# Loads at the four stage seams of a perceiver layer go into buffers that are already dead, one unused folding is dropped, and eight weight pieces of the last stage are rounded as four pairs

## The chip, the cores and the metric

One NeuronCore of one Trainium2 chip runs the whole kernel. The time is the device time of one execution in microseconds (us). The engines are PE (TensorE, matmuls and transposes), DVE (VectorE), ACT (ScalarE), POOL (GpSimd) and SP (SyncE, which here only issues DMA transfers and waits).

## The reference

One perceiver layer on x of shape (32, 32, 1024), that is 1024 rows of 1024, and a context of 32 x 257 x 256. Cut to what the stages compute:

```python
# 1, 2, 3: cross attention with folded weights
q_big  = einsum(hidden_q @ Wq.T, w_kc_q);  q_r = einsum(q_big, W_qr)
kv_rope = kv_c * cos + rotate_half(kv_c) * sin;  k_r = einsum(kv_rope, W_kr)
attn = softmax(q_r @ k_r);  ctx_lat = einsum(attn @ kv_rope, w_kc_kv)
x = x + ctx_lat.reshape(b, s, H * K) @ Wo.T
# 3, 4: self attention, its four weights rounded to -1, 0, 1 times their mean magnitude
x = x + bitlinear(softmax(Q @ K.T / 8) @ V, wo)       # over layernorm(x)
# 5: feed forward; activations and weights in blocks of 32 with a shared exponent
gate = mx_linear(x, w_gate);  up = mx_linear(x, w_up)  # over layernorm(x)
x = x + mx_linear(silu(gate) * up, w_down)
```

## The kernel before, in words

Every engine has its instruction stream written out by hand, and semaphores (class `Signal`) order them. The work is cut into five stages, each a block at whose end all engines meet; nothing of the next stage is issued before that.

1. `fold_and_query`: folded query weights, queries, and the rounding of 24 of 32 pieces of `w_down`, two at a time (`pair`).
2. `cross_attention`: 32 batch elements in 8 turns of 4 (`Fori` loops). At the end of a turn PE folds the queries of the next (`fold_queries`, 64 matmuls) and ACT copies them out (`folded_queries`, 16 copies); the eighth turn folds a ninth set that nobody reads. Beside it ACT and DVE round the gate and up weights. After the last turn SP loads the last four heads of Wo into the 64 KB per partition tensor `big`, and ACT stores the latents of the last turn (line 1040).
3. `cross_out`: for each of 8 row tiles of 128, PE multiplies the latents (`lat`, two buffers, loaded from DRAM) with Wo in `big` (line 1415, 64 fp32 matmuls of 512 columns in the trace), DVE adds x, normalizes and quantizes, PE transposes. DVE also makes the four ternary matrices of stage 4, 32 strips of 128 rows, and ACT stores them. When the last product is done, SP loads three of them into `big` (lines 1264 to 1268) and then stores the last x1 tile.
4. `self_attention`: 8 row tiles, software-pipelined; the fourth ternary matrix comes at its start. The last row tile ends in a chain of DVE, PE and ACT work and a store of `x3` to DRAM (line 1630).
5. `feed_forward`. First half: 64 steps, 8 groups of 512 columns (m) times 8 row tiles (t). A step is 16 matmuls on PE (line 2138, 8 gate and 8 up), a silu on ACT (line 2030), on DVE the product with up (line 2081) and six quantizing instructions (`mx_units`, lines 257 to 274), a scaling on POOL (line 283) and a copy on ACT (`place`, line 2021). PE works into four pairs of PSUM banks, so it may start step n once DVE has made the product of step n - 4. After step 3 of each m DVE rounds one of the last eight pieces of `w_down` (`piece`). Gate and up weights of group m are loaded into one of two buffers when group m - 2 is done. Second half: 8 row tiles of the down product (line 2167).

Buffers `x3`, `gu` and `shared` of stage 5 are tensors of their own; `big` is closed at the end of stage 4.

Of the kernel before, what the change touches and what calls it, by code (L numbers as in the profile page):

```python
# [25 lines left out]
P = 128  # L26
# [67 lines left out]
class CrossInputs:  # L94


    def __init__(self, nc, es, stack, sb):
        self.wkr = sb(stack, "wkr", [P, H // 2, DC])
# [12 lines left out]
    def load(self, eng, a, part):  # L111

        if part == 0:
            for dst, name in ((self.end, "end"), (self.wkr, "wkr_t"), (self.sin, "sin"),
                              (self.cos, "cos")):
                eng.dma_start(dst[:], a[name]).then_inc(self.fixed_in.sem, 16)
        elif part == 1:
            eng.dma_start(self.kckv[:], a["kckv_t"]).then_inc(self.fixed_in.sem, 16)
        else:
# [3 lines left out]
                          .rearrange("m p j i -> p m j i")).then_inc(self.w_in[u].sem, 16)  # L123

# [161 lines left out]
def perceiver_layer(nc, a, phases=99):  # L286
    es = ExitStack()
    with es:
# [8 lines left out]
        identb = sb(es, "identb", [P, P], BF16)  # L297
        early = es.enter_context(ExitStack())
        ident = sb(early, "ident", [P, P])
# [15 lines left out]
        big = sb(early, "big", [P, H, D])  # L315
        wo_in = Signal(nc, es, "wo_in", 16)
        tern_in = Signal(nc, es, "tern_in", 48)

        cross = ExitStack()
        with cross:  # L320
            first = CrossInputs(nc, es, cross, sb)
# [5 lines left out]
        if phases >= 3:  # L327
            rest = ExitStack()
            with rest:
# [3 lines left out]
                          big, wo_in, tern_in)  # L333
                if phases >= 4:
                    self_attention(nc, es, a, sb, psum, banks, ident, identb, wmean, power, x1_d, x2_d, x3_d,
                                   ternary_d, xq_t, xs, big, tern_in)
        early.close()
        if phases >= 5:
            feed_forward(nc, es, a, sb, banks, identb, x2_d, x3_d, gate_up_q, down_q)
# [378 lines left out]
def cross_attention(nc, es, a, sb, psum, banks, ident, queries_d, end_d, latent_d, gate_up_q, wo,  # L718
# [15 lines left out]
    with st:  # L734
# [57 lines left out]
        with nc.Block() as block:  # L792
            @block.sync
            def _(sp):
# [33 lines left out]
                with sp.Fori(0, TURNS) as turn:  # L828
# [12 lines left out]
                    for u in range(U):  # L841
                        load_keys(U * turn + u + 4, u % 2)
                        for k in AROUND[u]:
                            send_around(U * turn + k + 2)

                            if k < 2:
# [6 lines left out]
                                .then_inc(q_stored.sem, 16)  # L853
                for k in (2, 3):
# [188 lines left out]
            def _(act):  # L1043
# [10 lines left out]
                def steps(turn, first):  # L1054
                    for u in range(U):
# [23 lines left out]
                with act.Fori(1, TURNS) as turn:  # L1079
                    steps(turn, False)  # L1080
                turned_weights(act, B - 1)
# [68 lines left out]
            def _(pe):  # L1150
# [11 lines left out]
                def steps(turn, first):  # L1162
                    for u in range(U):
# [13 lines left out]
                        if u == U - 1:  # L1177
# [5 lines left out]
                with pe.Fori(1, TURNS) as turn:  # L1183
                    steps(turn, False)
                mix(pe, B - 1, U - 1, B + 1)
                make_latents(pe, TURNS - 1)
def cross_out(nc, es, a, sb, banks, identb, wmean, power, latent_d, x1_d, ternary_d, xq_t, xs,
              wo, wo_in, tern_in):
# [4 lines left out]
    with st:  # L1193
        lat = sb(st, "lat3", [P, 2, H, P])
# [42 lines left out]
        with nc.Block() as block:  # L1237
            @block.sync
            def _(sp):
                for u in range(2):  # L1240
                    x1_stored[u].open(sp)
                sp.dma_start(gains[:, :, :], a["gains"][:, 0:3, :]).then_inc(fixed_in.sem, 16)
                for u in range(2):
                    sp.dma_start(lat[:, u, :, :], latent_d[u]).then_inc(lat_in[u].sem, 16)
                    sp.dma_start(x[:, u, :], x_v[u]).then_inc(x_in[u].sem, 16)

                def tile(t, u, load):

                    if load:
                        sp.wait_ge(out_done.sem, out_done.at(t + 1))  # L1250
                        sp.dma_start(lat[:, u, :, :], latent_d[t + 2]).then_inc(lat_in[u].sem, 16)
# [10 lines left out]
                sp.wait_ge(out_done.sem, out_done.at(NT))  # L1262
# [3 lines left out]
                for m in (1, 0, 2):  # L1266
# [62 lines left out]
            def _(dve):  # L1329
                order = Order(dve_order)  # L1330
                x1_ready.open(dve)
                dve.wait_ge(fixed_in.sem, fixed_in.at(1))
# [19 lines left out]
                with dve.Fori(0, NT // 2) as i:  # L1352
                    order.start(2 * per * i)
                    for u in range(2):
# [34 lines left out]
                        dve.wait_ge(hn_ready.sem, hn_ready.at(t + 1))  # L1389
                        for m in range(3):  # L1390
# [13 lines left out]
            def _(pe):  # L1404
                out_done.open(pe)
                turned.open(pe)
                pe.wait_ge(wo_in.sem, wo_in.at(10))

                def product(u, i, t):
                    pe.wait_ge(lat_in[u].sem, lat_in[u].at(i + 1))  # L1410

                    pe.wait_ge(x1_ready.sem, x1_ready.at(t - 1))
                    for hf in range(2):
                        for h in range(H):
                            ins = pe.matmul(banks[2 * u + hf], lat[:, u, h, :],  # L1415
# [15 lines left out]
                product(0, 0, 0)  # L1431
# [5 lines left out]
                product(1, NT // 2 - 1, NT - 1)  # L1437
# [4 lines left out]
def self_attention(nc, es, a, sb, psum, banks, ident, identb, wmean, power, x1_d, x2_d, x3_d, ternary_d,  # L1442
                   xq_t, xs, big, tern_in):
# [6 lines left out]
    with st:  # L1450
# [4 lines left out]
        v_sb = sb(st, "v_sb", [P, 2, D])  # L1455
# [80 lines left out]
        with nc.Block() as block:  # L1536
            @block.sync
            def _(sp):
# [4 lines left out]
                with sp.Fori(0, NT) as t:  # L1543
# [683 lines left out]
```

## Time and the profile before

| | |
|---|---|
| median of 3 runs | 1690.1 us (1687.82 to 1691.9) |
| the profiled execution: its time, its span | 1691.49 us, 1689.7 us |
| PE busy in the span | 1406.5 us (83%) |
| DVE busy | 1283.0 us (76%) |
| ACT busy | 660.6 us (39%) |
| POOL busy | 120.1 us (7%) |
| DMA read and written | 195.66 and 58.75 MB |

Times in the rows below are counted from the start of the span. The profiled execution lies 1.4 us above the median, and its time is 1.8 us more than its span. Stages 3, 4 and 5 begin at about 746.6, 1015.4 and 1265.6 us, where SP issues their first loads.

### The profile page before, as it was taken

How to read it: one execution, taken by the hardware profiler on the slowest of the kernel's cores; microseconds unless marked ns; L12 is line 12 of the kernel's file. 1: busy time of each engine (PE TensorE's matmuls, PEld its weight loads, DVE VectorE, ACT ScalarE, POOL GpSimd, SP SyncE). 2: the span in 40 equal slices, each digit the busy share in tenths (PEclk: the TensorE clock that was granted, in tenths of full speed). 3: DMA queues.
4: the chain of work that ended last, by engine and by line, in shares of the span. 5: the costliest groups of instructions: out<-in, count | busy, mean ns of one | idle time of the engine just before them, and what ended most of it. 6: DMA issues, size and time to landing. Idle time of an engine off the chain costs nothing. (4 is left out here: it accounts for less than half of the span.)

```text
span 1689.7 us, 23822 instructions
## 1 busy us (share of the span) xinstructions
PE 1406.5 (83%) x6792; PEld 838.4 (50%) x6792; DVE 1283.0 (76%) x2303; ACT 660.6 (39%) x1302; POOL 120.1 (7%) x184
## 2 busy tenths in 40 slices
PE   5999768887887887859999957989837998896998
PEld 5766345565565564634444424555523443344554
DVE  5999589999999999933888882788755999996111
ACT  2333455666656666620222223555511222222000
POOL 1010000000000000000000000000001332232000
PEclk8999888998999998979999978999958999997999
DMA  8999554554554554554363552111116522200111
GB/s 300 337 404 412 185 170 158 166 196 145 178 199 142 180 198 140 183 222 169 125 226 147 197 201 75 50 39 62 37 52 229 180 99 80 106 0 25 50 62 62
DMA packets 113853, 261.50 MB, mean 155 GB/s; under 512 B 10448, under 2 KB 39024, under 8 KB 111120
## 3 DMA queue, kind: packets, MB, share of 16 engines
q1 hardware_dynamic: 89616, 186.48, 31.7%
q10 hardware_dynamic: 24192, 74.46, 11.7%
q8 instruction: 23, 0.38, 0.1%
q14 instruction: 22, 0.18, 0.0%
HBM read 195.66 MB, written 58.75 MB: 151 GB/s over the span
## 5 line engine op out<-in xcount | busy, mean ns | idle before, releaser
L2138 PE MATMUL psum<-gu,x 128*128 128x512 bf16 x1024 | 236.4, 396 | 34.3 <-DVE silu L2081 20.3
L1415 PE MATMUL psum<-big,lat 128*128 128x512 f32 x512 | 223.8, 598 | 16.3 <-DMA lat<-latent_d 16.3
L2138 PEld LDWEIGHTS psum<-gu,x 128*128 x1024 | 103.7, 101 | 166.8 <-issue 56.0
L1132 PE MATMUL psum<-at_t,kr 128*128 128x512 f32 x256 | 136.6, 683 | 43.2 <-ACT at_t L1017 43.2
L1415 PEld LDWEIGHTS psum<-big,lat 128*128 128x128 f32 x512 | 97.7, 192 | 137.2 <-issue 137.2
L1113 PE MATMUL psum<-kr_t,qs 128*128 128x257 f32 x512 | 117.6, 382 | 7.2 <-ACT qs L977 4.8
L2021 ACT ACTIVATE mid<-mq 128x512 bf16 (+1 forms) x64 | 40.3, 630 | 191.1 <-POOL mq L283 191.1
L693 PE MATMUL psum<-big 128*128 128x512 f32 x256 | 112.5, 595 | 0.0
L2167 PE MATMUL psum<-down,shared 128*128 128x512 bf16 x512 | 111.1, 379 | 0.2
L1113 PEld LDWEIGHTS psum<-kr_t,qs 128*128 128x128 f32 x512 | 95.4, 190 | 30.2 <-issue 12.3
L1132 PEld LDWEIGHTS psum<-at_t,kr 128*128 128x128 f32 x256 | 52.7, 216 | 108.2 <-issue 102.0
L1789 PE MATMUL psum<-big,xq_t 128*128 128x512 bf16 x384 | 96.4, 405 | 9.0 <-ACTq L66 5.8
L142 POOL TENSOR_TENSOR sd<-ve,power 128x1 f32<-128x1 f32 x40 | 28.4, 709 | 1038.9 <-DVE ve L1370 747.9
L1144 PE MATMUL psum<-cx,kckv 128*128 128x128 f32 x512 | 67.6, 300 | 26.7 <-ACT cx L1026 26.7
L2111 DVE TENSOR_TENSOR x<-psum,x 128x512 f32<-128x512 f32 x16 | 10.3, 687 | 103.5 <-PE psum L2167 103.5
L1144 PEld LDWEIGHTS psum<-cx,kckv 128*128 128x128 f32 x512 | 66.1, 214 | 33.3 <-issue 31.7
L2167 PEld LDWEIGHTS psum<-down,shared 128*128 128x128 bf16 x512 | 49.8, 98 | 60.2 <-ACT shared L2048 0.7
L997 ACT ACTIVATE at<-psum,nmax 128x257 f32<-128x257 f32 x128 | 59.3, 487 | 43.3 <-DVE nmax L955 43.3
L693 PEld LDWEIGHTS psum<-big 128*128 128x128 f32 x256 | 47.7, 190 | 55.5 <-issue 55.5
L1092 PE MATMUL psum<-qg,wkr 64*128 64x128 f32 x576 | 54.7, 341 | 22.9 <-ACT qs L977 9.5
L1314 ACT ACTIVATE xq<-xn 128x1024 bf16<-128x1024 f32 x24 | 25.4, 1057 | 109.1 <-DVE xn L248 109.1
L283 POOL TENSOR_TENSOR mq<-v,bmax 128x512 bf16<-128x512 fp8e4 x64 | 67.0, 1047 | 0.0
(186 smaller groups left out, 2546.7 us busy)
## 6 DMA issues: line engine op xcount, KB each, us to landing
w<-in_gate_up SPq DMA_DIRECT2D x18, 1024.0 KB, 5.6
rows<-in_bit_w ACTq DMA_DIRECT2D x32, 512.0 KB, 7.3
big<-in_gate_up SPq DMA_DIRECT2D x16, 1024.0 KB, 8.8
gate_up_q<-q SPq DMA_DIRECT2D x32, 512.0 KB, 3.4
raw<-in_bit_w ACTq DMA_DIRECT2D x32, 512.0 KB, 6.0
gu<-gate_up_q SPq DMA_DIRECT2D x16, 1024.0 KB, 6.6
w<-in_down SPq DMA_DIRECT2D x12, 1024.0 KB, 10.3
kv<-in_ctx SPq DMA_DIRECT2D x36, 256.0 KB, 3.4
```

The costliest lines, as they stand in the source:

```text
L283: return eng.tensor_tensor(out=q, in0=v8, in1=scale.to_broadcast(list(q.shape)), op=ALU.mult)
L693: ins = pe.matmul(banks[n % 4], fold[:, j, m * P:(m + 1) * P], hq_t[:, j, hf * 512:(hf + 1) * 512], start=j == 0, stop=j == DT - 1)
L997: act.activation(at[:, v, t, :], banks[t][:, 0:L], ACT.Exp, bias=nmax[:, v, t:t + 1], accum_out=esum[:, v, t:t + 1])\
L1092: ins = pe.matmul(banks[4 + h % 4][:, cc * P:(cc + 1) * P], wkr[rows, h // 2, cc * P:(cc + 1) * P], qg[rows, h // 2, :], start=True, stop= ...
L1113: ins = pe.matmul(banks[t][:, 0:L], qs[:, u, cc, t * P:(t + 1) * P], kr_t[:, u % 2, cc, :], start=cc == 0, stop=cc == CH - 1)
L1132: ins = pe.matmul(banks[6 + cc][:, :], kr[:, u, j, cc * P:(cc + 1) * P], at_t[:, j, :], start=j == 0, stop=j == NC - 1)
L1144: ins = pe.matmul(banks[4 + f % 2][:, s * P:(s + 1) * P], kckv[:, 4 * f + s, cc, :], cx[:, cc, 4 * f + s, :], start=cc == 0, stop=cc == CH ...
L1415: ins = pe.matmul(banks[2 * u + hf], lat[:, u, h, :], wo[:, h, hf * 512:(hf + 1) * 512], start=h == 0, stop=h == H - 1)
L1789: ins = pe.matmul(banks[hf], xq_t[:, m, c, bass.ds(t * P, P)], tern[:, m, c, half(hf)], start=c == 0, stop=c == DT - 1)
L2021: act.activation(mid[:, t, bass.ds(m * IC, IC)], mq[:, t % 2, :], ACT.Copy)\
L2138: ins = pe.matmul(banks[2 * s + half], x3[:, t, c, :], gu[:, v, half:2 * PPC:2, c * P:(c + 1) * P], start=c == 0, stop=c == JL - 1)
L2167: ins = pe.matmul(banks[4 + 2 * u + hf], mt[:, u, j, :], down[:, 16 * hf:16 * (hf + 1), j, :], start=j == 0, stop=j == BLK - 1)
```

## The change

**End of stage 2.** `wkr`, the weights of the folding, becomes a view of a tensor `shared` that outlives the stage. The eighth turn is written out after the loop, without the ninth folding on PE and ACT. `wkr` is then dead, and SP loads the latents of the first turn into it, ahead of the last heads of Wo. Stage 3 begins its product with these; its other loads are issued in another order.

```diff
+                sp.wait_ge(lat_stored.sem, lat_stored.at(1))
+                sp.dma_start(first.wkr.rearrange("p h c -> p (h c)"),
+                             latent_d[0].rearrange("p h t -> p (h t)")).then_inc(wo_in.sem, 16)
                 for k in (2, 3):
...
                         if u == U - 1:
                             magnitude(act, turn + 1, 0)
-                            folded_queries(act, turn + 1)
+                            if not last:
+                                folded_queries(act, turn + 1)
...
+                sp.dma_start(x[:, 0, :], x_v[0]).then_inc(x_in[0].sem, 16)
+                sp.dma_start(lat[1], latent_d[1]).then_inc(lat_in[1].sem, 16)
+                sp.dma_start(x[:, 1, :], x_v[1]).then_inc(x_in[1].sem, 16)
                 sp.dma_start(gains[:, :, :], a["gains"][:, 0:3, :]).then_inc(fixed_in.sem, 16)
...
-                pe.wait_ge(wo_in.sem, wo_in.at(10))
+                pe.wait_ge(wo_in.sem, wo_in.at(11))
```

**End of stage 3.** The last product runs over heads in groups of four, both column halves per head, and a group's part of `big` takes a ternary matrix as soon as the group is done.

```diff
-                sp.wait_ge(out_done.sem, out_done.at(NT))
...
-                for m in (1, 0, 2):
+                for k, m in enumerate((1, 0, 2)):
+
+                    sp.wait_ge(wo_in.sem, wo_in.at(12 + k))
...
+                for k, group in enumerate((1, 0, 2, 3)):
+
+                    for h in range(4 * group, 4 * group + 4):
+                        for hf in range(2):
...
+                    if k < 3:
+                        ins.then_inc(wo_in.sem, 16)
```

**End of stage 4.** `big` lives to the end; stage 5's `gu`, `x3` and `shared` are views of it (`FeedInputs`). Once the last projection has read the ternary matrices, SP loads the gate and up weights of group 0 and the first four `x3` tiles; stage 5 then starts with tiles 4 to 7, and PE waits for them at t = 3 where it waited at t = 1.

```diff
+                sp.wait_ge(projected.sem, projected.at(6 * NT))
+                for hf in range(2):
+                    early_in.load_half(sp, 0, hf)
+                sp.wait_ge(x3_stored.sem, x3_stored.at(4))
+                early_in.load_tiles(sp, 0, slice(0, 4))
+                sp.wait_ge(x2_ready.sem, x2_ready.at(NT))
+                sp.dma_start(x2_v[NT - 1], x2[:, :]).then_inc(x2_stored.sem, 16)
```

**Stage 5, first half.** The eight pieces are four pairs. ACT takes their magnitudes (lines 2068 to 2075 of after), DVE does the rest in three parts: at t = 4 and t = 6 of an even group and t = 0 of the odd group behind it. SP waits for the third part before it loads the next pair.

```diff
-                    if m > 1:
-                        sp.wait_ge(w_rounded.sem, w_rounded.at(m - 1))
-                        load_raw(m)
+                    if m % 2 and m < 2 * PAIRS - 1:
+
+                        sp.wait_ge(w_rounded.sem, w_rounded.at(m // 2 + 1))
+                        load_pair(m // 2 + 1)
...
+                        if t == 3 and pair is not None:
+                            magnitude(pair)
...
-                        if s == 3:
-                            piece(k, k % 2)
-                    order.counted(per)
-                order.start(STEPS // 8 * per)
+                        if k % 2 == 0 and s == 4:
+                            shift_pair(k // 2)
+                        if k % 2 == 0 and s == 6:
+                            round_pair(k // 2)
+                        if k % 2 == 1 and s == 0:
+                            clamp_pair(k // 2)
```

What stands on ACT at the end of stage 2, before (the loop body's last rows, then what follows the loop; `qs` are folded queries, `at` the attention weights, `cx` first the mixed context and then the latents):

```order
L977 ACTIVATE qs<-psum 128x2x4x32
L1004 ISA
L1006 ACTIVATE at<-at,rsum 128x256 x4
L1079 REGISTER_ALU
L1079 COMPARE_AND_BRANCH
L1017 ACTIVATE at_t<-psum 128x512 x2
L1026 ACTIVATE cx<-psum,end_t 128x16x32 x2
L1036 ACTIVATE cx<-psum 128x512 x4
L1040 DMA latent_d<-cx 128x2048
```

and after, where the turn is straight code:

```order
L1059 ACTIVATE cx<-psum,end_t 128x16x32 x2
L1021 ACTIVATE c<-w 128x2048
L1039 ACTIVATE at<-at,rsum 128x256 x4
L1050 ACTIVATE at_t<-psum 128x512 x2
L1059 ACTIVATE cx<-psum,end_t 128x16x32 x2
L1069 ACTIVATE cx<-psum 128x512 x4
```

The division of `at` now follows the magnitudes `c` (line 988 before, 1021 after) at once; the 16 copies of `qs` ahead of it are gone.

What SP issues from the first load of stage 5 on, before:

```order
L1947 DMA x<-x_d 128x1024
L1952 DMA gu<-gate_up_q 128x4x1024 x2
L1958 DMA x<-x_d 128x7x1024
L1962 DMA shared<-in_down 128x1024 x2
L1952 DMA gu<-gate_up_q 128x4x1024 x2
L1979 DMA down<-down_q 128x6x1024
L1952 DMA gu<-gate_up_q 128x4x1024 x2
L1962 DMA shared<-in_down 128x1024
L1979 DMA down<-down_q 128x6x1024
```

and after (the first five rows stand at the end of stage 4; line 142 loads gate and up weights, 148 `x3` tiles, 2005 a pair):

```order
L142 DMA big<-gate_up_q 128x4x1024 x2
L148 DMA big<-x_d 128x4x1024
L1609 DMA x_d<-x 128x1024
L1587 UNCONDITIONAL_BRANCH
L1996 UNCONDITIONAL_BRANCH
L148 DMA big<-x_d 128x4x1024
L2005 DMA big<-in_down 128x2x1024
L142 DMA big<-gate_up_q 128x4x1024 x2
L2005 DMA big<-in_down 128x2x1024
L2023 DMA down<-down_q 128x6x1024
L142 DMA big<-gate_up_q 128x4x1024 x2
L2023 DMA down<-down_q 128x6x1024
```

Group 0's weights and four tiles moved across the seam; the second L2005 and everything under it now stand behind the wait for the first pair's third part.

## Rows read from the trace of the kernel before

**Rows 1.** Windows: busy of PE, PEld, DVE, ACT, POOL, granted clock, DMA share, GB/s

```profile
800.00:900.00 100.00, 100.00 (x297) 46.35 (x296) 87.77 (x162) 24.70 (x27) 5.69 (x6) 1.00 0.45 164
1400.00:1500.00 100.00, 89.22 (x392) 39.23 (x390) 92.85 (x215) 26.77 (x48) 29.76 (x48) 0.95 0.23 79
1600.00:1690.00 90.00, 85.11 (x463) 44.87 (x460) 13.08 (x20) 8.03 (x8) 0.00 (x0) 0.99 0.16 58
```

**Rows 2.** The chain that ended last, stage 5: start, us, what

```profile
1267.00 13.69 DMA x<-x_d
...
1305.61 0.70 DVE bmax L257
...
1308.67 0.70 DVE bmax L257
...
1337.70 0.70 DVE silu L2081
...
1535.01 0.70 DVE silu L2081
```

**Rows 3.** Timeline, end of stage 2: start, us, engine, line, [idle before <-releaser]

```profile
715.54 1.91 ACT L988 ACTIVATE c<-w 128x2048 bf16<-128x2048 bf16 x1 [1.95 <-DVE q L934]
717.36 5.84 ACT L977 ACTIVATE qs<-psum 128x256 f32<-128x256 f32 x16
723.07 1.71 ACT L1006 ACTIVATE at<-at,rsum 128x256 f32<-128x256 f32 x4
731.88 1.16 SPq L857 DMA_DIRECT2D big<-in_wo_t  x2
742.13 0.35 ACTq L1040 DMA_DIRECT2D latent_d<-cx  x1
746.57 0.34 SPq L1242 DMA_DIRECT2D gains<-in_gains  x1
757.78 32.39 PE L1415 MATMUL psum<-big,lat 128*128 128x512 f32 x69 [16.32 <-DMA lat<-latent_d]
```

**Rows 4.** Window as in rows 1, while the last heads of Wo load

```profile
732.25:739.25 7.00, 6.22 (x49) 5.39 (x48) 0.00 (x0) 1.88 (x3) 0.00 (x0) 1.00 0.99 358
```

**Rows 5.** DMA issues 729 to 745 us: KB each, median us to landing

```profile
latent_d<-cx ACTq DMA_DIRECT2D x1, 1024.0 KB, 3.9
```

**Rows 6.** Timeline, seam of stages 3 and 4

```profile
1012.25 2.83 ACT L1318 ACTIVATE xq_t<-psum 128x1024 bf16<-128x1024 bf16 x3
...
1015.36 3.51 POOL L1553 MEMSET diag<- 128x4096 f32 x1 [17.92 <-POOLq L1237]
...
1019.19 5.14 PE L1789 MATMUL psum<-big,xq_t 128*128 128x512 bf16 x16 [5.76 <-ACTq L66]
```

**Rows 7.** Timeline, start of stage 5

```profile
1265.60 0.33 SPq L1947 DMA_DIRECT2D x<-x_d  x1
...
1271.80 5.14 PE L2138 MATMUL psum<-gu,x 128*128 128x512 bf16 x16 [9.86 <-DMA gu<-gate_up_q]
...
1277.05 0.69 DVE L2081 TENSOR_TENSOR silu<-silu,psum 128x512 f32<-128x512 f32 x1 [16.27 <-PE psum L2138]
```

**Rows 8.** Timeline of DVE in stage 1, one pair of `w_down` pieces

```profile
70.02 0.69 DVE L189 TENSOR_TENSOR most<-c 128x1024 bf16<-128x1024 bf16 x1
...
73.88 2.29 DVE L522 SCALAR_TENSOR_TENSOR w<-c,w 128x2048 f32<-128x2048 bf16 x1
...
78.53 1.23 DVE L531 TENSOR_TENSOR q<-q,top 128x2048 bf16<-128x2048 bf16 x1
...
80.94 1.22 DVE L179 TENSOR_SCALAR c<-w 128x2048 uint16<-128x2048 uint16 x1
```

**Rows 9.** Timeline of a step in stage 5

```profile
1312.89 0.58 ACT L2030 ACTIVATE silu<-psum 128x512 f32<-128x512 f32 x1
...
1314.03 0.68 DVE L2081 TENSOR_TENSOR silu<-silu,psum 128x512 f32<-128x512 f32 x1
```

**Rows 10.** Timeline of PE in stage 5

```profile
1437.37 27.80 PE L2138 MATMUL psum<-gu,x 128*128 128x512 bf16 x128 [3.39 <-DVE silu L2081]
1470.26 30.76 PE L2138 MATMUL psum<-gu,x 128*128 128x512 bf16 x128 [5.09 <-DVE silu L2081]
```

More of the change, by code:

```diff
@@ L1052, in _, with steps @@
                 turned_kr(act, 0, 0)
-                def steps(turn, first):
+                def steps(turn, first, last=False):
                     for u in range(U):
@@ L1078, in _ @@
                 steps(0, True)
-                with act.Fori(1, TURNS) as turn:
+                with act.Fori(1, TURNS - 1) as turn:
                     steps(turn, False)
+                steps(TURNS - 1, False, True)
                 turned_weights(act, B - 1)
@@ L1160, in _, with steps @@
                 turn_kr(pe, 0, 0)
-                def steps(turn, first):
+                def steps(turn, first, last=False):
                     for u in range(U):
@@ L1176, in steps @@
                                 make_latents(pe, turn - 1)
-                        if u == U - 1:
+                        if u == U - 1 and not last:
                             pe.wait_ge(mixed_out.sem, mixed_out.at(CH * b))
@@ L1182, in _ @@
                 steps(0, True)
-                with pe.Fori(1, TURNS) as turn:
+                with pe.Fori(1, TURNS - 1) as turn:
                     steps(turn, False)
+                steps(TURNS - 1, False, True)
                 mix(pe, B - 1, U - 1, B + 1)
@@ L1913, in sig @@
             return Signal(nc, es, "p5_" + name, unit, ahead)
[L1915 to L1917 removed]
+        x3_in, gate_in, up_in = early_in.x3_in, early_in.gate_in, early_in.up_in
         down_in = sig("down_in", 16)
@@ L2065, in piece, with round_pair @@
+                def round_pair(k):
+                    pair = down[:, DNE + 2 * k:DNE + 2 * k + 2, :, :]
                     dve.wait_ge(order.sem, order.so_far())
-                    block_scales(dve, order, amax[:, :], p2[:, :], low_e[:, :], top[:, :], low[:, :])
-                    shift(dve, order, w[:, v, :, :], c, over_first(low_e[:, :], BLK), w[:, v, :, :],
-                          order)
+                    dve.scalar_tensor_tensor(out=w, in0=c, scalar=W_SHIFT, in1=w, op0=ALU.mult,
+                                             op1=ALU.add).then_inc(order.sem, order.one())
@@ L2069, in piece @@
                     dve.wait_ge(order.sem, order.so_far())
-                    rounded(dve, order, w[:, v, :, :], c, down[:, DNE + k, :, :],
-                            over_first(top[:, :], BLK), over_first(low[:, :], BLK), w_rounded)
-                    dve.wait_ge(w_rounded.sem, w_rounded.at(k + 1))
-                per = 8 * 5 + 1 + 5 + 4 + 2 + 2
+                    dve.scalar_tensor_tensor(out=pair, in0=c, scalar=-W_SHIFT, in1=w, op0=ALU.mult,
+                                             op1=ALU.add).then_inc(order.sem, order.one())
@@ new lines, in clamp_pair @@
+                def clamp_pair(k):
+                    pair = down[:, DNE + 2 * k:DNE + 2 * k + 2, :, :]
+                    dve.wait_ge(order.sem, order.so_far())
+                    dve.tensor_tensor(out=pair, in0=pair, in1=over_middle(top, BLK), op=ALU.min)\
+                        .then_inc(order.sem, order.one())
+                    dve.wait_ge(order.sem, order.so_far())
+                    dve.tensor_tensor(out=pair, in0=pair, in1=over_middle(low, BLK), op=ALU.max)\
+                        .then_inc(w_rounded.sem, 1)
@@ L2075, in _ @@
                 for k in range(STEPS // 8):
-                    order.start(k * per)
                     for s in range(8):
```

159 lines of the change are left out of this document (89 added, 70 removed).

## The prediction

> **What bounds the kernel now.** I read the windows first. They show three different limits: in stage 3 PE is busy without a gap (100.00 of 100 us) while DVE has room; in the first half of stage 5 DVE is the fuller engine and PE idles a tenth of the time; at the end PE works alone [rows 1]. So a microsecond of DVE work is worth nothing in stage 3 and a microsecond in stage 5, and time taken from a seam ahead of either is worth its full length, as long as the first work behind the seam was what waited.
>
> The chain of waits gives the pulse of stage 5. Two steps start 3.06 us apart (1305.61 and 1308.67; I use 3.07, since the six periods below fit it), and from 1337.70 to 1535.01 lie six groups of eight steps, 32.88 us each [rows 2]. Eight steps are 24.56 us, so the rounding of a piece costs 8.33 us of DVE in each group. The product at 1535.01 is step 60; four steps on, at 1547.3, DVE has finished step 63. What follows, to the end of the span, is the tail of PE and is not touched.
>
> Then the seams, in the timeline. At the end of stage 2 ACT takes the magnitudes for a weight pair (715.54 to 717.45), copies the ninth folding (717.36 to 723.20) and only then divides the attention weights (723.07), on which PE waits; the latents are stored at 742.13, stage 3 issues its loads at 746.57 and PE starts at 757.78, having waited for a load of latents that stood behind 1.5 MB of gains [rows 3]. At the seam of stages 3 and 4 ACT is at work until 1015.08, POOL's memset of `diag` runs 1015.36 to 1018.87, and PE starts at 1019.19, released by ACT, which itself waits for that memset [rows 6]. At the start of stage 5 the loads go out at 1265.60, PE starts at 1271.80 when gate weights are there, and DVE's first product is at 1277.05, 5.25 us later [rows 7]; PE's second step then waits for seven tiles of `x3`, the 13.69 us of DMA in the chain [rows 2].
>
> **The change, part by part.**
>
> *End of stage 2.* Without the folding the division follows the magnitudes at 717.4 in place of 723.07: 5.7 us earlier. Everything to the store of the latents hangs on it, so the store is issued at 736.5 (its landing takes 3.9 us in the quiet case [rows 5]). DVE's own end of the stage, just before SP's loads of Wo at 731.88, does not move, so SP now has one 1 MB load of latents and two of Wo under way when the store comes. The rate there is 358 GB/s, and the 2.5 MB of a store and two loads are through at 739.25 [rows 4]; a third load alone would make it 742.2. At 737.5, when the latents' store begins to move, 1.7 MB of the loads are left. If both queues share the rate, the store's 1.05 MB are through after 2.1 MB, at 743.4, and all of it at 745.1. Stage 3 begins half a microsecond after the store has landed, at 744, and PE can start when latents and Wo are there: 745.3. Against 757.78 that is 12.5 us. Bounds: a store as quick as in [rows 5] and loads that it does not slow, PE at 743.5, gain 14.3; a rate a fifth lower, since reads and a write now mix, PE at 748, gain 9.8.
>
> The Trainium skill, "DMA: Bandwidth & Descriptors", section "Queues, rings and completion order", says that a DMA engine takes turns between the queues it has work for, a packet at a time. By this the store gets its half and the gain is the 12.5; were it first in, first out over both queues, the store would land near 745.7 and the gain would be 11.3. No row here tells the two apart.
>
> x, gains and the raw strips of the ternary matrices come later relative to PE than before, but DVE needs x only after the first product, some 30 us, and the product is what bounds the stage [rows 1]. Nothing of the 12.5 is lost there.
>
> *End of stage 3.* 0 us. The same 64 matmuls in another order end at the same time. The three ternary matrices land earlier, but what ends this stage is ACT's last copy, and what starts the next is POOL's memset [rows 6]; neither waits for DMA. If these covers were gone the early load would be worth up to 3.8 us (1019.19 against 1015.36); a loss could come only from the matrices' 6 MB beside the last raw strips, which DVE needs some 20 us after they are issued. I take 0, bounds -1 and +1.
>
> *End of stage 4.* The tail of DVE, PE, ACT and the last store are as before, so SP stands at 1265.6 again. The new loads (3 MB) go out some 40 us earlier, when the last projection is done, and are hidden. PE starts at 1266.0 instead of 1271.8. Its first step is at the low clock, 5.25 us to the first product: 1271.3. The second to fifth follow at PE's pace, 3.47 us (27.80 for eight steps at full clock [rows 10]), since tiles 4 to 7 (1 MB) land before PE gets to t = 3, 12 us in.
>
> *Pairs.* In stage 1 the same instructions on the same shapes stand in the trace: after the magnitudes, maxima, scales and clamp from below take 3.86 us (70.02 to 73.88), the two shifts 4.65 (to 78.53), the two bounds 2.41 (to 80.94) [rows 8], 10.9 in all. Two pieces cost 16.7. So 5.7 us less DVE per pair, 23 in all.
>
> *Magnitudes on ACT.* They cost 1.91 us for this size [rows 3]. They are not free: ACT makes a silu that ends 0.56 us before DVE's product needs it (1313.47, 1314.03 [rows 9]), and the magnitudes stand just ahead of the silu of t = 4. So that product comes 1.9 - 0.56, about 1.4 us, late, once per pair. Bounds 0 (if ACT's copy runs ahead) and 1.9.
>
> *The sum for stage 5.* DVE's products: 1271.3, 1274.8, 1278.2, 1281.7, and t = 4 at 1285.9 (PE at 1285.1, plus 0.8 for the silu, here less since the pace is PE's). Step 4 and the first part end at 1292.9, steps 5 and 6 at 1299.0, the second part at 1303.7, steps 7 and 8 at 1309.8, the third part at 1312.3. Then 55 steps (168.9), three pairs (32.8) and three late silus (4.2): 1518.2, against 1547.3 before. Gain 29.1.
>
> *Weights.* One thing moves the wrong way: SP waits for the third part of a pair before it loads the next and, behind it, the gate and up weights of the next even group. At 1312.3 a pair, a quarter of the down weights (1.5 MB), gate and up go out, 4.7 MB, 12 to 13 us at the rate of [rows 4], up at about 1326. PE, at most four steps ahead of DVE, would want gate near 1323.7 and up at 1325.4: a microsecond or two of waiting. DVE wants the step at 1333.8, so it is covered by 5 us. If that cover is gone, each microsecond counts fully, three times.
>
> Sum: 12.5 + 0 + 29.1 = 41.6 us off the profiled 1691.5, that is 1650, and since it lies 1.4 above the median of 1690.1, 1649 for the median.
>
> **The rivals.**
>
> *PE becomes the bound of stage 5.* DVE needs 49.1 + 10.9 + 1.4 = 61.5 us for sixteen steps; PE needs 55.6 at full clock, and DVE's three interruptions and the late weights make it idle, after which it runs low: the group after an idle of 5.09 took 30.76 instead of 27.80 [rows 10]. Three such per sixteen steps are 8.9, 64.5 in all: 3 us more over 3.75 periods, 11 us, 1660. Against it: PE idles only when it is four steps ahead, so a PE that is the bound would not idle.
> This is also what the Trainium skill warns of in "TensorE: Matmul & The Clock Gate", section "A second HAM failure mode: psum-queue depth-cycling": many short idles while cycling through banks cost clock again and again. The trace has one such idle per group and pays 0 to 3 us; by that page it would be the case of 1660 or worse.
>
> *The end of stage 2 drains slower*: 9.8 in place of 12.5, 1652. *ACT's magnitudes are hidden* (PE or POOL sets the pace there anyway, or the copy runs ahead): up to 5 us more, 1644.
>
> *One seam does nothing*, because another wait (instruction loading of the written-out turn, a barrier) takes its place: 1660 to 1668, the pairs' 23 us alone being certain from [rows 8].
>
> *Slower.* Gate and up weights of groups 2, 4 and 6, late behind the clamp wait. To give back 41.6 and 3.4 more they must starve PE 15 us each, beyond 5 of cover: landing some 33 us after issue. Against it: in [rows 2] the seven tiles, with other loads under way, came in 13.69. It would give 1694 or more.
>
> **How the numbers follow.** Forecast 0.65, PE the bound 0.13, slow drain 0.07, magnitudes hidden 0.07, a seam for nothing 0.04, slower 0.03, no net change 0.01. About 0.2%, 3.4 us, is what a measurement of this kernel can tell from none. Faster 0.96, same 0.01, slower 0.03. The range 1640 to 1661 leaves out the seam that does nothing, the slower case and a part of PE the bound.
>
> **What would show it.** In the new profile: no folding behind the seventh turn, the store near 736.5, PE's first product of stage 3 at 745 (right if 743.5 to 749) and the stage's later rows earlier by that; the seam at `diag` unchanged, with ACT, POOL and PE at the same distances; PE's first step 0.4 us after SP's first load of stage 5; DVE's sixteen steps in 61.5 us, its product at t = 4 idle by 1.4 on ACT's silu; DVE's last step ending 252.6 us behind SP's first load of stage 5, where it was 281.7. Wrong would be: DVE idle on PE's up products in groups 2, 4 or 6, or a granted clock under 0.9 in stage 5's first half.

## The result and the profile after

| | before | after |
|---|---|---|
| median | 1688.96 us (1686.03 to 1691.9, 4 runs) | 1662.4 us (1658.62 to 1666.15, 4 runs) |
| ratio, 95% interval | | 0.9843 (0.981 to 0.9876) |
| the profiled execution: its time, its span | 1691.49, 1689.7 us | 1665.03, 1663.2 us |
| busy PE, DVE, ACT, POOL | 1406.5, 1283.0, 660.6, 120.1 us | 1393.2, 1272.2, 662.1, 129.8 us |

The kernel became 26.6 us faster where 41.6 were forecast, and 1662.4 lies above the range's upper end, 1661: the direction was right and the size was not.

Windows of the kernel after, columns as in [rows 1]:

```profile
800.00:900.00 100.00, 100.00 (x317) 47.02 (x317) 84.46 (x163) 26.86 (x30) 6.24 (x7) 1.00 0.49 176
1300.00:1400.00 100.00, 89.68 (x404) 39.57 (x403) 91.96 (x204) 30.95 (x54) 36.06 (x54) 0.98 0.45 168
1400.00:1500.00 100.00, 90.12 (x396) 39.61 (x394) 91.29 (x190) 30.23 (x50) 33.49 (x46) 0.95 0.15 53
```

Stage 3 is bound by PE as in [rows 1], stage 5's first half by DVE. PE idles a tenth of that half and its clock is 0.95 to 0.98.

Timeline of the kernel after, end of stage 2, answering to [rows 3]:

```profile
717.73 1.91 ACT L1021 ACTIVATE c<-w 128x2048 bf16<-128x2048 bf16 x1 [2.28 <-DVE q L967]
719.54 1.69 ACT L1039 ACTIVATE at<-at,rsum 128x256 f32<-128x256 f32 x4
...
734.01 0.37 SPq L885 DMA_DIRECT2D shared<-latent_d  x1
734.42 1.27 SPq L890 DMA_DIRECT2D big<-in_wo_t  x2
...
738.17 0.35 ACTq L1073 DMA_DIRECT2D latent_d<-cx  x1
...
748.40 0.34 SPq L1278 DMA_DIRECT2D x<-in_x  x1
...
748.75 13.47 PE L1455 MATMUL psum<-big,shared 128*128 128x512 f32 x24 [11.24 <-DVEq L66]
```

The folding is gone and the division stands right behind the magnitudes. The store is issued 4.0 us earlier, not 5.7, because the magnitudes themselves start 2.2 us later than in [rows 3], a lag that is there before the change begins (below). From the store's issue to PE's first product (738.17 to 748.75) it is 10.58 us.

Timelines of the kernel after: the seam of stages 3 and 4, then the start of stage 5, answering to [rows 6] and [rows 7]:

```profile
1003.62 2.83 ACT L1355 ACTIVATE xq_t<-psum 128x1024 bf16<-128x1024 bf16 x3
...
1006.72 3.51 POOL L1614 MEMSET diag<- 128x4096 f32 x1 [17.92 <-POOLq L1273]
...
1010.93 2.34 PE L1850 MATMUL psum<-big,xq_t 128*128 128x512 bf16 x5 [6.13 <-ACTq L66]
```

```profile
1256.43 0.38 SPq L148 DMA_DIRECT2D big<-x_d  x1
...
1257.66 42.66 PE L2207 MATMUL psum<-big 128*128 128x512 bf16 x183 [4.90 <-issue]
...
1264.14 0.69 DVE L2148 TENSOR_TENSOR silu<-silu,psum 128x512 f32<-128x512 f32 x1 [12.53 <-PE psum L2207]
```

The first seam is unchanged: from ACT's copy to POOL's memset it is 3.10 us (3.11 in [rows 6]), and to PE's first weight load 6.90 (6.91). PE's first product that the rows show stands 7.31 us behind ACT's copy where it was 6.94; PE makes one every 0.43 us there, so the record of one is probably missing. In stage 5 PE no longer waits for weights, but its first product needs 6.48 us in place of 5.25.

Timeline of the kernel after, DVE and POOL during the first pair (DVE's first row is the maxima, then the shifts, then a bound):

```profile
1281.61 2.60 DVE L216 TENSOR_TENSOR big<-big 128x1024 bf16<-128x1024 bf16 x4
...
1292.35 2.29 DVE L2127 SCALAR_TENSOR_TENSOR big<-big 128x2048 f32<-128x2048 bf16 x1
...
1294.67 3.16 DVE L2130 SCALAR_TENSOR_TENSOR down<-big 128x2048 bf16<-128x2048 bf16 x1
...
1305.13 2.10 DVE L2140 TENSOR_TENSOR down<-down,big 128x2048 bf16<-128x2048 bf16 x1
```

```profile
1281.85 0.49 POOL L2051 TENSOR_TENSOR spare<-identb 128x1 f32<-128x1 bf16 x1 [2.93 <-DVE v L301]
1282.30 1.04 POOL L310 TENSOR_TENSOR mq<-v,bmax 128x512 bf16<-128x512 fp8e4 x1
...
1292.59 2.09 POOL L2051 TENSOR_TENSOR spare<-identb 128x1 f32<-128x1 bf16 x1 [1.96 <-DVE v L301]
1294.64 1.04 POOL L310 TENSOR_TENSOR mq<-v,bmax 128x512 bf16<-128x512 fp8e4 x1
...
1304.13 1.03 POOL L2051 TENSOR_TENSOR spare<-identb 128x1 f32<-128x1 bf16 x1 [1.96 <-DVE v L301]
1305.11 1.04 POOL L310 TENSOR_TENSOR mq<-v,bmax 128x512 bf16<-128x512 fp8e4 x1
```

Read the two side by side. When a step is done, POOL has to scale its result (`mq`, line 310), and by then DVE is already in its part of the pair. POOL's one-element instruction takes 0.19 elsewhere; here it takes until DVE's running instruction ends (0.49, 2.09, 1.03). Then `mq` starts together with DVE's next instruction, and that one is long: 3.16 where its twin ahead of it took 2.29, 2.10 where [rows 8] has about 1.2. It happens once in each of the three parts.

Timeline of DVE after, the product at t = 4 of groups 2, 4 and 6, and of PE around the first late weights:

```profile
1342.24 0.69 DVE L2148 TENSOR_TENSOR silu<-silu,psum 128x512 f32<-128x512 f32 x1 [1.26 <-ACT silu L2083]
...
1405.95 0.69 DVE L2148 TENSOR_TENSOR silu<-silu,psum 128x512 f32<-128x512 f32 x1 [1.26 <-ACT silu L2083]
...
1469.67 0.69 DVE L2148 TENSOR_TENSOR silu<-silu,psum 128x512 f32<-128x512 f32 x1 [1.26 <-ACT silu L2083]
```

```profile
1319.59 1.90 PE L2207 MATMUL psum<-big 128*128 128x512 bf16 x8 [1.02 <-DMA big<-gate_up_q]
1322.20 36.43 PE L2207 MATMUL psum<-big 128*128 128x512 bf16 x168 [0.71 <-DMA big<-gate_up_q]
```

Sixteen steps take 63.71 us, the late silu 1.26 of it. PE waits 1.02 and 0.71 us for late weights, and DVE for none of it.

**Where the time went.** Four marks cut the span into five stretches: the first weight magnitudes of stage 2 on ACT, PE's first product of stage 3, SP's first load of stage 5, and the end of DVE's last step (its next copy). Two executions of the kernel before are shown; the second is from the experiments below.

| stretch, us | before | before again | after |
|---|---|---|---|
| start to the first magnitudes | 250.01 | 250.91 | 252.08 |
| to PE in stage 3 | 507.77 | 509.12 | 496.67 |
| to the first load of stage 5 | 507.82 | 507.34 | 507.68 |
| to the end of the last step | 281.69 | 278.63 | 263.33 |
| to the end of the span | 142.4 | 142.4 | 143.4 |

### The profile page after: what moved, and what is told of

It is laid out like the page before. It is cut to its first block and busy times, and to the rows that moved or that the text cites. A ratio compares the mean times of both kernels' runs of the same rounds, so it can differ in the third digit from the quotient of the medians.

```text
span 1663.2 us, 23340 instructions
## 1 busy us (share of the span) xinstructions
PE 1393.2 (84%) x6710; PEld 831.1 (50%) x6728; DVE 1272.2 (76%) x2239; ACT 662.1 (40%) x1290; POOL 129.8 (8%) x184
## 5 line engine op out<-in xcount | busy, mean ns | idle before, releaser
L2207 PE MATMUL psum<-big 128*128 128x512 bf16 x1024 | 232.0, 389 | 25.2 <-issue 18.5
L2207 PEld LDWEIGHTS psum<-big 128*128 x1024 | 102.1, 100 | 154.8 <-issue 40.2
L1167 PE MATMUL psum<-at_t,kr 128*128 128x512 f32 x256 | 133.0, 668 | 42.0 <-ACT at_t L1050 42.0
L1455 PE MATMUL psum<-big,shared 128*128 128x512 f32 x256 | 113.7, 606 | 11.2 <-DVEq L66 11.2
L2236 PE MATMUL psum<-down,big 128*128 128x512 bf16 x512 | 112.2, 382 | 0.3
L2065 ACT ACTIVATE mid<-mq 128x512 bf16<-128x512 bf16 x64 | 40.3, 630 | 177.5 <-POOL mq L310 177.2
L1850 PE MATMUL psum<-big,xq_t 128*128 128x512 bf16 x367 | 90.8, 398 | 10.7 <-ACTq L66 6.1
L1455 PEld LDWEIGHTS psum<-big,shared 128*128 128x128 f32 x256 | 49.4, 194 | 72.6 <-issue 72.6
L1455 PE MATMUL psum<-big,lat 128*128 128x512 f32 x192 | 83.0, 593 | 0.0
L2236 PEld LDWEIGHTS psum<-down,big 128*128 128x128 bf16 x512 | 50.1, 98 | 61.0 <-issue 1.7
```

The source lines that it names most:

```text
L1167: ins = pe.matmul(banks[6 + cc][:, :], kr[:, u, j, cc * P:(cc + 1) * P], at_t[:, j, :], start=j == 0, stop=j == NC - 1)
L1455: ins = pe.matmul(banks[2 * u + hf], lat[u][:, h, :], wo[:, h, hf * 512:(hf + 1) * 512], start=h == 0, stop=h == H - 1)
L1850: ins = pe.matmul(banks[hf], xq_t[:, m, c, bass.ds(t * P, P)], tern[:, m, c, half(hf)], start=c == 0, stop=c == DT - 1)
L2065: act.activation(mid[:, t, bass.ds(m * IC, IC)], mq[:, t % 2, :], ACT.Copy)\
L2207: ins = pe.matmul(banks[2 * s + half], x3[:, t, c, :], gu[:, v, half:2 * PPC:2, c * P:(c + 1) * P], start=c == 0, stop=c == JL - 1)
L2236: ins = pe.matmul(banks[4 + 2 * u + hf], mt[:, u, j, :], down[:, 16 * hf:16 * (hf + 1), j, :], start=j == 0, stop=j == BLK - 1)
```

## The experiments

Ten kernels; their medians against those of before from the same runs. The stretches are those of the table above.

**The kernel after once more.**

> The changed kernel once more, for a second trace. Theory A (a real shortfall): it comes out near 1662 us, ratio near 0.984 to the kernel before, and its trace again shows sixteen steps of stage 5 in 63.7 us and stage 3 beginning some 10 us behind the store of the latents. Rival (an unlucky execution): the time is nearer 1655 and the stretch before the last turn of stage 2 is 2 us shorter than in the first trace.

1663.45 us, ratio 0.9838 (0.9809 to 0.9867). Its stretches are 253.83, 496.33, 507.6, 263.3: all agree with after but the first, which is 1.8 us longer. Over the twelve traces that first stretch runs from 248.1 to 253.8 us, though no kernel changes anything in stage 1. So single spans differ by some us that no edit has caused, and what follows is judged by stretches.

**GpSimd waits until a pair's part has ended.**

```diff
                         if k % 2 == 0 and s == 4:
                             shift_pair(k // 2)
+                            parts_end[n] = (order.sem, order.so_far())
...
                     pool.wait_ge(v8_ready.sem, v8_ready.at(n + 1))
+                    if n in parts_end:
+                        pool.wait_ge(*parts_end[n])
```

(The same behind the other two parts; POOL's loop is written out.)

> POOL's scaling of the step behind which DVE runs a part of a pair waits until that part is done; everything is still computed. Theory A: the extra 0.6 to 0.9 us on one DVE instruction of each of the three parts (1.30 for 0.69, 3.16 for 2.29, 2.10 for 1.23) come from POOL's scaling running beside it; with POOL held the instructions take their short times, sixteen steps take 61.4 in place of 63.7 us, and the kernel is 9 us faster than the changed one (four pairs of 2.35), near 1653. Rival B: the long times belong to the tensors' new places inside big; they stay, and the time stays near 1662 or grows. Rival C: the delayed scaling holds up DVE through the ring of two, and the gain is eaten.

1652.01 us, ratio 0.9774 (0.975 to 0.9797). Instructions of DVE by shape, in stage 5, of the kernel after and of this one (count, total us, mean ns):

```profile
L2130 DVE SCALAR_TENSOR_TENSOR down<-big 128x2048 bf16<-128x2048 bf16 x4 | 12.6, 3161 | 0.1
...
L2140 DVE TENSOR_TENSOR down<-down,big 128x2048 bf16<-128x2048 bf16 x4 | 8.4, 2096 | 0.1
L216 DVE TENSOR_TENSOR big<-big 128x512 bf16<-128x512 bf16 x4 | 5.2, 1296 | 0.1
```

```profile
L2114 DVE SCALAR_TENSOR_TENSOR down<-big 128x2048 bf16<-128x2048 bf16 x4 | 9.2, 2291 | 0.1
...
L2124 DVE TENSOR_TENSOR down<-down,big 128x2048 bf16<-128x2048 bf16 x4 | 4.9, 1225 | 0.1
...
L216 DVE TENSOR_TENSOR big<-big 128x512 bf16<-128x512 bf16 x4 | 1.7, 425 | 0.1
```

Each of the three falls by 0.87 us, whatever its length. The tensors stand at the same places in `big` as in the kernel after, so their place is not the reason (rival B). Sixteen steps take 61.10 us (DVE's products at t = 4 stand at 1337.36, 1398.46 and 1459.62), 2.61 less, exactly three times 0.87, and the stage's stretch is 252.7 us where it was 263.3. POOL's wait costs nothing that shows.

**ACT's magnitudes behind the silu of t = 4.**

```diff
+                        if t == 4 and pair is not None:
+                            magnitude(pair)
                         if t > 0:
                             place(m, t - 1)
...
-                        if t == 3 and pair is not None:
-                            magnitude(pair)
```

> ACT takes a pair's magnitudes behind the silu of t = 4 instead of ahead of it. Theory: the idle time of 1.26 us on DVE's product at t = 4 goes, and about 0.6 in the first group: 3 x 1.26 + 0.6 = 4.4 us, near 1658. Rival: the copy to mid that now comes later, or magnitudes that are not ready when DVE has finished step 4, give it back: 1662.

1654.65 us, ratio 0.9791 (0.9769 to 0.9813). Stage 5 takes 258.7 us, 4.6 less, and sixteen steps 62.36, 1.35 less: the late silu, four times. The median fell by more, 8.8 us against the 1663.45 of the kernel after; in the profiled execution a further 4.0 us against the first trace of after are the first stretch, 248.1 us, where the edit does nothing. I take 4.6 as the edit's.

**The first latents loaded by ACT's queue, in the middle of the last turn.**

```diff
-                sp.wait_ge(lat_stored.sem, lat_stored.at(1))
-                sp.dma_start(first.wkr.rearrange("p h c -> p (h c)"),
-                             latent_d[0].rearrange("p h t -> p (h t)")).then_inc(wo_in.sem, 16)
...
                             magnitude(act, turn, 3)
+                            if last:
+                                act.wait_ge(lat_stored.sem, lat_stored.at(1))
+                                act.dma_start(wkr.rearrange("p h c -> p (h c)"),
+                                              latent_d[0].rearrange("p h t -> p (h t)"))\
+                                    .then_inc(wo_in.sem, 16)
```

> The load of the first turn's latents into the dead folding weights is issued by ACT in the middle of the last turn, not by SP ahead of Wo at its end. Theory A: the store of the last latents lands late because it comes through behind everything SP has issued (3 MB and a store); with 1 MB less it lands 2.5 to 3 us sooner, stage 3 begins that much sooner, and the kernel takes 1659 to 1660. Rival B: the store lands late because of the two Wo loads' form or because it is a write; nothing moves, 1662.

1660.26 us, ratio 0.9828 (0.9795 to 0.9861), not to be told from after by the median. The trace tells it. Timeline of this kernel:

```profile
738.32 0.34 ACTq L1070 DMA_DIRECT2D latent_d<-cx  x1
746.15 0.34 SPq L1280 DMA_DIRECT2D x<-in_x  x1
746.50 3.75 PE L1457 MATMUL psum<-big,shared 128*128 128x512 f32 x4 [8.84 <-DVEq L66]
```

From the store to PE it is 8.2 us, 2.4 less than after. Not all of it is a gain: the store itself is issued 0.6 to 1.0 us later behind the first magnitudes (486.70 us, 486.09 and 485.68 in the two traces of after), so the stretch to PE in stage 3 is shorter by 1.5 to 1.8 us (494.88): theory A, with less than it said. The DMA queues show why the store takes so long. In the kernel after, where q1 carries SP's transfers and q10 ACT's (packets, MB, share), first from 738.2 to 742 us, then from 742 to 748:

```profile
DMA packets 182, 1.29 MB, mean 338 GB/s; under 512 B 25, under 2 KB 25, under 8 KB 25
...
q1 hardware_dynamic: 182, 1.29, 99.7%
```

```profile
DMA packets 287, 2.03 MB, mean 339 GB/s; under 512 B 39, under 2 KB 39, under 8 KB 39
...
q10 hardware_dynamic: 144, 1.05, 41.4%
q1 hardware_dynamic: 143, 0.98, 41.2%
```

The store is issued at 738.17, and until 742 not one packet of it moves: SP's loads go on alone. Its first packet is at 742.55, 4.4 us after the issue. From then on the two queues share nearly evenly (0.65 and 0.61 MB in the next 3 us). In the kernel before, with nothing else under way, the first packets of the store moved 0.9 us after its issue. The edit does not end the hold-up: here the store's first packet comes 3.6 us after the issue, but by then only 0.08 MB of SP's loads are left to share with.

**The down pieces one by one, all else as after.**

```diff
-                        if k % 2 == 0 and s == 4:
-                            shift_pair(k // 2)
-                        if k % 2 == 0 and s == 6:
-                            round_pair(k // 2)
-                        if k % 2 == 1 and s == 0:
-                            clamp_pair(k // 2)
+                        if s == 3:
+                            piece(k, k % 2)
```

(With what belongs to it: SP loads single pieces, DVE takes the magnitudes.)

> The changed kernel, with the eight down pieces of the last stage taken one by one again, magnitudes on VectorE, as before the change; everything else of the change stays. Theory A (a pair saves what the two traces show, 65.8 against 63.7 us for sixteen steps, because three of its VectorE instructions run beside GpSimd's scaling): the pairs are worth 2.1 us times 3.75 periods, 7.7 us, so 1662.4 + 7.7 = 1670 us. Theory B (the prediction's price, 10.9 us per pair against 16.7 for two pieces and 1.4 for the late silu, 4.3 us a pair, and the miss lies elsewhere in the stage): 1662.4 + 17 = 1679 us.

1672.26 us, ratio 0.9903 (0.9877 to 0.9928). The stage takes 271.6 us, 8.2 more than after: theory A. Theory B's 1679 lies 5 us above the slowest run of this kernel. Instructions of DVE by shape over 63 us of this kernel:

```profile
L216 DVE TENSOR_TENSOR big<-big 128x512 bf16<-128x512 bf16 x2 | 2.6, 1294 | 0.1
```

A single piece meets POOL too, but once: two slowed instructions in sixteen steps against the pair's three.

**Gate and up weights and tiles of x3 loaded at the start of stage 5.**

```diff
-                sp.wait_ge(projected.sem, projected.at(6 * NT))
-                for hf in range(2):
-                    early_in.load_half(sp, 0, hf)
-                sp.wait_ge(x3_stored.sem, x3_stored.at(4))
-                early_in.load_tiles(sp, 0, slice(0, 4))
...
-                early_in.load_tiles(sp, 1, slice(4, NT))
+                early_in.load_tiles(sp, 0, slice(0, 1))
+                for hf in range(2):
+                    early_in.load_half(sp, 0, hf)
+                early_in.load_tiles(sp, 1, slice(1, NT))
```

(PE then waits for the tiles ahead of its second step.)

> The changed kernel, with the gate and up weights of group 0 and the tiles of x3 loaded at the start of stage 5 again, in the order of before. Theory A (the early loads are worth what PE's start and its wait for the tiles cost before: of the 18.4 us that the stage got shorter 7.7 are the pairs', so 10.7 are the loads'): 1662.4 + 10.7 = 1673 us, PE starting about 6 us after the first load in place of 1.2. Theory B (the early 3 MB disturb the last stores of stage 4 or the residual's load, which the late loads would give back): under 1670 us.

1668.67 us, ratio 0.9881 (0.9853 to 0.9909). The stage takes 270.2 us, 6.9 more, not 10.7. Timeline of this kernel's PE:

```profile
1260.81 5.07 PE L2205 MATMUL psum<-big 128*128 128x512 bf16 x16 [10.02 <-DMA big<-gate_up_q]
...
1268.77 31.47 PE L2205 MATMUL psum<-big 128*128 128x512 bf16 x145 [2.89 <-DMA big<-x_d]
```

PE waits 2.89 us for the seven tiles where the first trace of before has 4.14. Neither theory had the reason: the 10.7 contained 3.1 us that only that one execution of before had, as the second one shows. Against the second the stage got 15.3 us shorter (278.63 to 263.33), and the pairs' 8.2 and the early loads' 6.9 make 15.1.

**The kernel before once more.**

> The kernel before once more, for its trace. Theory A (the first execution's 13.69 us for seven tiles of x3 and the low clock of the step behind them were its own, the later kernels' transfers of the same tiles took 12.2 to 12.5 and the step behind them ran at full clock): the second product comes 17.8 us behind SP's first load of stage 5 in place of 20.9, and the stage takes 278.6 us in place of 281.7. Theory B (they belong to the kernel before): 20.9 and 281.7 us.

1690.16 us (one run). The stage takes 278.63 us and the second product stands 17.78 us behind the first load (1267.37 and 1285.15), theory A in both. PE's second step in this execution, from its timeline:

```profile
1281.42 18.95 PE L2138 MATMUL psum<-gu,x 128*128 128x512 bf16 x87 [2.61 <-DMA x<-x_d]
```

The windows of this step in the first execution of before and in the kernel with the late loads show what differed:

```profile
1281.00:1286.50 5.50, 5.43 (x18) 2.21 (x19) 0.01 (x1) 1.12 (x2) 0.56 (x1) 0.69 1.05 391
```

```profile
1268.70:1272.50 3.80, 3.73 (x18) 1.81 (x19) 0.45 (x2) 1.12 (x2) 1.19 (x2) 1.00 1.04 392
```

In the first PE had idled 4.14 us and did the step at a granted clock of 0.69; in the kernel with the late loads it had idled 2.89 and kept full clock, and so it did in this second execution of before, behind 2.61. Of the 3.1 us, 1.4 are tiles that came later and 1.7 the slower step (5.42 us from PE's start to DVE's product, 3.73 here).

**The ternary matrices loaded after the last product again.**

```diff
                 tern_all = matrices(wo)
+                sp.wait_ge(out_done.sem, out_done.at(NT))
                 for k, m in enumerate((1, 0, 2)):
```

> The changed kernel, but the ternary matrices are loaded only after the last product of stage 3 again. Theory A (this seam is set by ACT's last copy and GpSimd's memset of diag, not by a transfer): the same time, 1662.4 us within 2, and ACT, GpSimd and PE at the seam at the same distances. Theory B (the early load hides part of the seam): up to 3.8 us slower.

1662.48 us, ratio 0.9837 (0.9809 to 0.9865): no difference. SP issues the three loads at 981.60 where the kernel after has them at 959.52, and the seam does not feel it:

```profile
1005.04 2.83 ACT L1356 ACTIVATE xq_t<-psum 128x1024 bf16<-128x1024 bf16 x3
...
1008.13 3.51 POOL L1615 MEMSET diag<- 128x4096 f32 x1 [17.93 <-POOLq L1273]
...
1012.35 1.91 PE L1851 MATMUL psum<-big,xq_t 128*128 128x512 bf16 x4 [6.13 <-ACTq L66]
```

ACT to the first product in the rows is 7.31 us in both kernels.

**The ninth folding left out of the kernel before, nothing else.**

```diff
-                            folded_queries(act, turn + 1)
+                            if not last:
+                                folded_queries(act, turn + 1)
...
-                        if u == U - 1:
+                        if u == U - 1 and not last:
```

(The last turn is written out after the loop.)

> The kernel before, with one part of the change alone: the ninth folding of the queries is left out (its result is never used). Theory A (the store of the latents is issued 5.7 us earlier but lands only when the loads that SP issued ahead of it are through, two of Wo here): from its issue to stage 3 it takes 6 to 6.5 us in place of 4.4, and the gain is 3.5 to 4 us: 1689.0 - 3.8 = 1685 us. Theory B (a store lands 3.9 us after its issue wherever it stands): the gain is 5.7 us, 1683.3 us. Theory C (SP's loads or a barrier set the start of stage 3): no gain, 1689 us.

1684.38 us, ratio 0.9972 (0.9953 to 0.999); 5.2 us by the medians, with an interval from 1.7 to 7.9, so the time alone decides nothing between A and B. From the first magnitudes to the store it is 488.11 us, 492.12 and 493.21 before: 4.0 to 5.1 less. From the store to SP's first load of stage 3 it is 5.38 where before has 4.44, and 504.75 us in all to PE's product, so 3.0 to 4.4 are gained: theory A in kind, the store waiting for loads a little less than it said. The size is uncertain by some 2 us, since the first of these distances is 486.09 us in after and 488.18 in the kernel with the late loads, whose stage 2 is the same.

**The three edits together.**

> The changed kernel with three edits together: GpSimd's scaling waits until a part of a pair has ended on VectorE, ACT's magnitudes stand behind the silu of t = 4, and ACT's queue loads the first latents in the middle of the last turn. Theory A (the three are separate costs: by the traces 10.6, 4.6 and 2.4 us): 1662.4 - 17.6 = 1645 us, stage 5 from its first load to the end of VectorE's last step in about 248 to 249 us. Theory B (once VectorE is freed TensorE or ACT becomes the bound of stage 5, at 55.6 us and more for sixteen steps, and the second saving is not seen): stage 5 stays near 252.7 us and the time near 1649 us.

1643.36 us (1642.12 to 1645.33), ratio 0.9733 (0.9715 to 0.9751): 19 us better than the changed kernel and the best of all. The store stands 7.0 us ahead of PE, stage 5 takes 247.65 us, and sixteen steps 59.75 (the first shifts of two pairs stand at 1285.07 and 1344.82). The three edits add up: stage 5 is 15.7 us shorter than after (10.6 and 4.6 singly) and the stretch at the end of stage 2 2.6 to 3.0. Another 1.4 us are in stages 3 and 4, where none of the edits acts; their cause stays open. PE does not take over. Windows of this kernel:

```profile
1300.00:1400.00 100.00, 94.78 (x436) 42.26 (x435) 92.74 (x220) 34.51 (x59) 33.41 (x56) 1.00 0.46 167
```

## Why the prediction was wrong, step by step

The profiled span fell by 26.5 us, 15.1 less than the 41.6 forecast. Of the 15.1 the table (with the first execution of before, on which the sum was made) gives 10.7 to stage 5, 2.1 to the time before stage 2, 1.4 to the end of stage 2, 1.0 to the tail, and -0.1 to stages 3 and 4.

- **Pairs: this step failed, in a term's size.** "In stage 1 the same instructions on the same shapes stand in the trace": the same shapes, but POOL does nothing beside them there. In stage 5 it scales at each step. Here each part loses 0.87 us to POOL, a term that the sum did not have. The three parts were to cost 10.9 us and took 4.60 + 5.40 + 3.27 = 13.3 (1281.61 to 1286.21, 1292.35 to 1297.75, 1303.88 to 1307.15). With POOL held back they cost 10.7, so the rows of stage 1 were good prices for an undisturbed DVE. Sixteen steps came to 63.71 in place of 61.5 (the sum's own terms, 49.1, 10.9 and 1.4, make 61.4), over 3.75 periods 8.3 us, more than half of the whole miss of 15.1. Holding POOL back alone brings the median to 1652, within the range.
- **Late silu: right.** 1.4 forecast, 1.26 measured, and moving the magnitudes gives 4.6 us back.
- **Start of stage 5: too short by 2.0 us.** PE starts 1.2 us behind the load, not 0.4, and the first product takes 6.48, not 5.25. The granted clock was 0.50 for 3.7 us and 0.67 for the next 2.9, where before it was 0.56 for 3.5 and then 1.00 (windows from PE's start). The price of the step at the low clock was taken from [rows 7], where nearly half of its products already ran fast (8 of them, in the last 1.8 us). In the other kernels with early loads the product took 5.8 to 6.5. What decides when the clock rises stays open.
- **Weights late but covered: right.** PE waits about 6 us in all over the stage for gate and up, DVE never.
- **End of stage 2: right within its bounds, for a reason partly wrong.** 11.1 us against the first trace of before, 12.5 against the second, 12.5 forecast; that the second hits the number is luck. From store to PE 8.8 us were reckoned and 10.6 and 10.7 measured in the two executions of the kernel after. The even sharing was right once both queues moved: 1.05 and 0.98 MB from 742 on. The section "Queues, rings and completion order" in the Trainium skill's "DMA: Bandwidth & Descriptors" says that engines take turns between queues; the trace agrees from 742.55 on, and not in the 4.4 us before, in which the store was issued and only SP's queue moved. So the step that failed here is when the sharing begins: 4.4 us after the issue, not 1. The store was then through together with the loads and not ahead of them, and the end of the stage stood behind its landing. It landed 9.7 us after its issue; the sum had about 7, and first in, first out would have given 9.2 (736.5 to 745.7).
- **End of stage 3: right**, 0 us, with and without the early load.
- **PE as the bound: rightly put low.** With DVE freed of 16 us more, PE still has spare time, 94.78 of 100 us busy. The windows' clock is 0.95 to 0.98 and not 1.00 because of the long idles: at and behind those of 3.71 us (before 1362.35), 3.62 (before 1426.07) and 4.46 (before 1489.79) the granted clock fell to the lower of its two levels (0.50, 1.2 GHz) for about 3.4, 3.4 and 6.8 us, while idles of 2.33 us and less left it at the upper (1.00, 2.4 GHz). With all three edits it was 1.00 from 1300 to 1400. By the Trainium skill, "TensorE: Matmul & The Clock Gate", section "A second HAM failure mode: psum-queue depth-cycling", short idles cost clock again and again; the trace shows this at the long idles and not at the short ones.
- **Not the change's:** the first stretch was 2.1 us longer than in the profile that the sum was made on, and the tail 1.0 (142.3 to 143.5 over the kernels read). The gain of 29.1 in stage 5 was reckoned from 281.7 us, of which 3.1 were that one execution's.

## What to carry to other kernels

A duration read in one stage is a price for another stage only if the neighbours are the same: look at what POOL does beside the row, not at the shape alone. When large DVE instructions are put behind a step whose result POOL then works on, let POOL wait for their end. Putting them where POOL is idle should serve as well, but was not tried here. If the work is cut into more parts, count how often they meet POOL. A store ahead of a barrier should not be issued behind megabytes of loads that could have gone out earlier.

## What the runs showed of the hardware that was not expected

- DVE and POOL take turns here. A DVE instruction with two inputs in SBUF that meets POOL's 1.04 us scaling is longer by 0.87 us whether it takes 0.43, 1.23 or 2.29 alone, and POOL in turn stands still until DVE's running one has ended, up to 2.09 us. DVE's product with PSUM and its reduction are not touched (0.68 and 0.69 us beside the scaling at 1289.59). The Trainium skill, "GPSIMD Engine Reference", section "Key points", says that GpSimd shares its SBUF interfaces with VectorE and contends "with DVE instructions in a 2-port perf mode or with two SBUF inputs". The trace agrees for two inputs, and the 0.87 is its price here.
- ACT's store of 1 MB began to move 4.4 us after its issue behind SP's loads, and 0.9 after it alone. In between lie 1.7 us (only the ninth folding left out), 2.6 (all three edits) and 3.6 (first latents by ACT's queue), with 0.70, 1.00 and 1.16 MB of SP's loads moved meanwhile, 1.47 in the kernel after. What holds it back, the traces do not show.
- The step behind an idle of PE of 4.14 us ran at a granted clock of 0.69, those behind 2.6 to 2.9 us at full clock. The slower step is 1.7 of the 3.1 us by which the second product of stage 5 differs between the two executions of before.
